# First attention of a transformer-like kernel: softmax divided after the product with the values, the last 16 keys' softmax once for all heads, bias rows spread by matrix products

### Which function is being tuned?

```python
# x: 16 x 112 x 512, ctx_1024: 16 x 375 x 256; H = 16 heads of HD = 32
def _L0_xattn_ref(x, y, ...):
    y_dca, y_main = y[:, -16:, :], y[:, :-16, :]          # the last 16 keys, the other 359
    kv_dca = (y_dca @ Wkv_dca + bkv_dca).reshape(b, 16, 2, H, HD)
    k_dca = _ln(kv_dca[:, :, 0], kn_dca_w, kn_dca_b); v_dca = kv_dca[:, :, 1]
    q = _ln((x @ Wq + bq).reshape(b, s1, H, HD), qn_w, qn_b)
    kv = concatenate([y_main @ Wk + bk, y_main @ Wv + bv], -1).reshape(b, s2, H, 2 * HD)
    k, v = _ln(kv[..., :HD], kn_w, kn_b), kv[..., HD:]
    ctx = _attn(q, k, v) + _attn(q, k_dca, v_dca)         # two softmaxes, summed
    return ctx @ Wo + bo
x = x + _L0_xattn_ref(_layernorm(x), ctx_1024, ...)       # the phase that the diff touches
x = x + _L0_ffn_ref(...); x = x + _L1_xattn_ref(...); x = x + _L1_ffn_ref(...)
```

### What does the change do?

The block that made the identity is gone, and its three instructions stand at the head of the attention's GpSimd program. Key weights are loaded and centred in two halves. The bias rows (keys, queries, last keys) are loaded as one row on one partition and spread by products with a row of ones into three banks, which ACT copies out; the value biases are added to the transposed output as a column. In the loop ACT writes undivided exponentials of 359 columns; the reciprocal sums of four heads are widened, transposed by PE, copied by ACT and multiplied into the product with the values. ACT takes all copies of transposed probabilities and of values. The last 16 keys' scores for all 32 heads are 8 products into one bank, with one softmax of 112 x 512, 4 transposes and 8 products. The weights for the queries are loaded ahead of those for the values.

```diff
-def phase_constants(nc, ident, neg_half):
...
-    UB, EB, WARM = 8, 7, 16
+    WARM, WARM_MORE = 12, 4
...
-            sp.dma_start(wk[:, :, :], A["a0_wk"].rearrange("(t p) n -> p t n", p=P)).then_inc(w_k, 16)
+            sp.dma_start(wk[:, 0, :], A["a0_wk"][0:P, :]).then_inc(w_k[0], 16)
             sp.dma_start(pre.ctxT[0][:, :, 0, :], A["ctxT"][:, :, 0, :]).then_inc(pre.ctxT_in[0], 16)
-            sp.dma_start(x_all[:, 0, :], A["x"][0]).then_inc(first_in, 16)
+            sp.dma_start(wk[:, 1, :], A["a0_wk"][P:2 * P, :]).then_inc(w_k[1], 16)
+            sp.dma_start(x_all[:, 0, :], A["x"][0]).then_inc(x_in, 16)
+            sp.dma_start(wq[:, :, :], ...).then_inc(w_q, 16)
             sp.dma_start(wv[:, :, :], ...).then_inc(w_v, 16)
-            sp.dma_start(wq[:, :, :], ...).then_inc(w_q, 16)
...
-            for b in range(B):
-                sp.dma_start(vals[KR - ND:KR, b, KT - 1, :], vd[b * ND:(b + 1) * ND, :]).then_inc(vd_patch, 16)
...
-            act.dma_start(bias[:, 0:2 * D], A["a0_bias"][0:2 * D].partition_broadcast(P)).then_inc(first_in, 16)
+            act.dma_start(rows_in[:, :], A["a0_bias"][0:3 * D].unsqueeze(0)).then_inc(rows_loaded, 16)
...
-            act.dma_start(bq, A["a0_bias"][2 * D:3 * D].partition_broadcast(P)).then_inc(params_late, 16)
-            act.dma_start(bd[0:DR, :], A["a0_bias"][3 * D:5 * D].partition_broadcast(DR)).then_inc(params_late, 16)
...
+            def exp(n):
+                act.wait_ge(maxes, n + 1)
+                if n >= 4:
+                    act.wait_ge(pts, n - 3)
+                act.activation(probs[:, n % 4, 0:NM], scores_bank(n)[0:S, 0:NM], ACT.Exp, bias=nmax[:, n % 4:n % 4 + 1],
+                               accum_out=sums[:, n:n + 1]).then_inc(exps, 1)
...
+            def take_rT(i, src):
+                if i:
+                    act.wait_ge(o_done, i)
+                act.activation(rT[:, :], src, ACT.Copy).then_inc(rT_out, 1)
...
-                act.activation(scores_bank(n)[0:S, NM:KV], scores_bank(n)[0:S, NM:KV], ACT.Exp, bias=nmax[:, h % 4, 1:2],
-                               accum_out=sums[:, h % 4, 1:2]).then_inc(exps, 1)
...
+            def group_sums(i):
+                dve.wait_ge(exps, G * i + G)
+                link(dve.reciprocal(rsum[:, :], sums[:, G * i:G * i + G]))
+                dve.tensor_copy(r_wide[:, :].rearrange("p (j d) -> p j d", j=G), rsum[:, :].unsqueeze(2).broadcast_to([S, G, HD0])).then_inc(rsums, 1)
+
+            def o_out(i):
...
+                dve.tensor_tensor(o_part[:, :], obank[:, 0:S], rT[:, :], ALU.mult).then_inc(o_done, 1)
+                dve.wait_ge(o_done, i + 1)
+                dve.tensor_tensor(oT[:, b, g, :], o_part[:, :], oD[:, b, g, :], ALU.add).then_inc(oT_ready, 1)
...
-                    dve.reciprocal(rsum[:, h % 4, :], sums[:, h % 4, :]).then_inc(rsums, 1)
...
-                    dve.tensor_scalar(probs[:, h % 4, 0:NM], scores_bank(n)[0:S, 0:NM], rsum[:, h % 4, 0:1], None, ALU.mult)
-                    dve.tensor_scalar(probs[:, h % 4, NM:KV], scores_bank(n)[0:S, NM:KV], rsum[:, h % 4, 1:2], None, ALU.mult).then_inc(pnorms, 1)
...
+            for i, (dst, rows) in enumerate(((sbank[0], P), (sbank[1], S), (obank, DR))):
+                pe.matmul(dst[0:rows, :], ones[:, 0:rows], rows_in[:, i * D:(i + 1) * D], start=True, stop=True).then_inc(units, 1)
+            keep_warm(pe, ptbank, ident, WARM_MORE)
...
-            for half in range(2):
-                for c in range(CT):
-                    ins = pe.matmul(sbank[half][0:DR, :], dcaT[:, c, :], wd[:, c, half * D:(half + 1) * D],
...
+            for c in range(CT):
+                ins = pe.matmul(obank[0:DR, :], dcaT[:, c, 0:DR], wd[:, c, 0:D], start=c == 0, stop=c == CT - 1)
...
+                        if h == 1:
+                            pe.wait_ge(d_by_dve, D_RAW)
+                            for c in range(CT):
+                                ins = pe.matmul(obank[:, :], dcaT[:, c, DR:DR + P], wd[:, c, D:2 * D], ...)
...
+                        if h == 0:
+                            pe.wait_ge(d_by_dve, D_OWN_KEYS)
+                            for g in range(NG):
+                                for k in range(B):
+                                    ins = pe.matmul(tbank[0:S, place:place + G * ND], q_all[:, k, g, :], ...)
...
+                        if h == 4:
+                            for g in range(NG):
+                                ins = pe.transpose(tbank[:, g * S:(g + 1) * S], dexp[:, g * P:(g + 1) * P], ident[0:S, 0:S])
+                        if h == 5:
+                            for k in range(B):
+                                for g in range(NG):
+                                    ins = pe.matmul((wbank if k else tbank)[:, g * S:(g + 1) * S], vd_own[half, g, :], pdT[half, g, :], ...)
```

More of the change, by code:

```diff
@@ L143, in phase_attention0 @@
 def phase_attention0(nc, A, pre, ident, neg_half, x_all):
     SCALE = float(HD0) ** -0.5
-    UB, EB, WARM = 8, 7, 16
-    SPARE = (8, 10, 12)
-    KEYS, TOKENS, QUERIES, VALUES = (1, 2, 3), 4, (5, 6), ((6, 8, 7), (5, 7, 8))
-    KEYS_OUT, QUERIES_OUT, VALUES_OUT = (1, 2, 3), (4, 5), ((5, 7, 6), (4, 6, 7))
+    WARM, WARM_MORE = 12, 4
+    TO_PROJ = (B - 1) * H - 2
+    HEADS, GROUPS = B * H, B * NG
+    VORDER = (0, 2, 1)
     with ExitStack() as ctx:
         sb, bank, sem = tools(nc, ctx, "a0")
[L160 to L164, removed]
+        wq_flat, wd_flat = sb("wq", [P, DT * D]), sb("wd", [P, CT * 2 * D])
+        wq, wd = wq_flat[:, :].rearrange("p (t n) -> p t n", t=DT), wd_flat[:, :].rearrange("p (t n) -> p t n", t=CT)
+        wk, wv, wo = sb("wk", [P, CT, D]), sb("wv", [P, CT, D]), sb("wo", [P, DT, D])
+        ones = sb("ones", [1, P])
+        bias, bo = sb("bias", [P, 3, D]), sb("bo", [S, D])
+        bk, bq, bdk = (bias[:, i, :] for i in range(3))
+        columns = sb("columns", [P, 6 + 2 * NG])
@@ L185, in phase_attention0 @@
         ctxT = pre.ctxT[0]
[L187 to L197, removed]
+        set_up = sem("set_up")
+        MADE = 4
@@ new lines, in phase_attention0 @@
+        kq_hi, kq_split = sem("kq_hi"), sem("kq_split")
+        rows_loaded, cols_loaded, x_in = sem("rows_loaded"), sem("cols_loaded"), sem("x_in")
+        w_k = [sem(f"w_k{c}") for c in range(CT)]
+        w_q, w_d, w_v, w_o = (sem(n) for n in ("w_q", "w_d", "w_v", "w_o"))
+        centred, bias_out = sem("centred"), sem("bias_out")
+        units, trs = sem("units"), sem("trs")
+        proj_out = [sem("proj0_out"), sem("proj1_out")]
+        q_cen, squared, msqs, rooted, inverted, normed = (sem(n) for n in ("q_cen", "squared", "msqs", "rooted", "inverted", "normed"))
@@ new lines, in phase_attention0 @@
+        keys_ready, q_affine, q_ready = (sem(n) for n in ("keys_ready", "q_affine", "q_ready"))
+        Q_AFFINE, Q_FIRST = (1, 3), 2
+        scores, maxes, exps, rsums, pts, pt_done, rT_out, pvs, o_done, oT_ready = (sem(n) for n in (
+            "scores", "maxes", "exps", "rsums", "pts", "pt_done", "rT_out", "pvs", "o_done", "oT_ready"))
+        wos, xn_ready, x_biased, x_done = (sem(n) for n in ("wos", "xn_ready", "x_biased", "x_done"))
+        d_by_pe, d_by_dve, d_by_act = (sem(n) for n in ("d_by_pe", "d_by_dve", "d_by_act"))
@@ L303, in _ @@
                     if h == 8:
-                        pool.tensor_tensor(x_all[:, b, :], x_all[:, b, :], bo[0:S, :], ALU.add).then_inc(x_biased, 1)
+                        pool.wait_ge(w_o, 32)
+                        pool.tensor_tensor(x_all[:, b, :], x_all[:, b, :], bo[:, :], ALU.add).then_inc(x_biased, 1)
+                    if ahead and h == 9:
+                        normalise_last_keys()
                     if ahead and h >= 12:
@@ L330, in square, with take_values @@
+            def take_values(i, b):
+                t = VORDER[i]
+                act.wait_ge(units, VALUES[b][i])
+                rows = value_rows(t)
+                act.activation(vals[0:rows, b, t, :], proj[t // 2][0:rows, :], ACT.Copy).then_inc(proj_out[t // 2], 1)
             def square(k, b):
+                rows = unit_rows[k]
                 if k < KT:
-                    act.wait_ge(unit_v, EB * b + KEYS_OUT[k])
+                    act.wait_ge(proj_out[k % 2], proj_use(b, k // 2 + 1))
@@ L348, in exp @@
[L348 to L359 removed]
+                    act.wait_ge(q_cen, b + 1)
@@ L361, in root @@
+                act.activation(sq[0:rows, k % 2, :], cen[0:rows, k, :], ACT.Square, scale=HD0 ** -0.5).then_inc(squared, 1)
             def root(k):
@@ L364, in root, with chunk, pt_out @@
                 act.activation(rstd[0:unit_rows[k], k, :], msq[0:unit_rows[k], k, :], ACT.Sqrt).then_inc(rooted, 1)
-            act.activation(sums[:, 2, 0:1], ident[0:S, 0:1], ACT.Sqrt, scale=0.0)
+            def chunk(c, b):
+                act.wait_ge(trs, CHUNKS_T[b][c])
+                act.activation(keysT[:, c, :], chunk_bank(c, b)[:, 0:NM], ACT.Identity, bias=kb, scale=kw).then_inc(keys_ready, 1)
+            def exp(n):
```

(210 more changed lines are left out.)

468 lines of the change are left out of this document (272 added, 196 removed).

### What did one profiled run look like?

How to read it: one execution, slowest core, us unless ns; L and a number is a source line. 1 busy time by engine, 2 the same in 40 slices (tenths; PEclk the granted TensorE clock), 3 DMA queues, 4 the chain that set the end, 5 groups by cost and what they waited for, 6 DMA issues and landing times. The chain is left out here.

```text
span 387.5 us, 6183 instructions; the slowest of 8 cores (384.1 to 387.5 us)
## 1 busy us (share of the span) xinstructions
PE 346.5 (89%) x2095; PEld 267.5 (69%) x2095; DVE 259.7 (67%) x634; ACT 198.8 (51%) x693; POOL 129.5 (33%) x163
## 2 busy tenths in 40 slices
PE   5599889889969998989999999999787879999996
PEld 5234444555547766778788878888676659999974
DVE  0568887887956876849766676657666256899510
ACT  1024654785745757659565566466354124575300
POOL 1034195469105562323445473214004031700000
PEclk9699999999999999999999999999999999999999
DMA  5982797000000007300810030102059425000000
GB/s 122 251 291 61 218 244 130 2 3 0 3 1 3 0 0 191 136 2 0 273 44 13 0 108 3 54 2 104 5 137 323 181 77 215 0 2 3 0 19 30
DMA packets 17170, 31.47 MB, mean 81 GB/s; under 512 B 4722, under 2 KB 5234, under 8 KB 17140
## 3 DMA queue, kind: packets, MB, share of 16 engines
q1 hardware_dynamic: 16372, 30.13, 26.3%
q10 hardware_dynamic: 768, 0.95, 0.9%
HBM read 30.56 MB, written 0.46 MB: 80 GB/s over the span
## 5 line engine op out<-in xcount | busy, mean ns | idle before, releaser
L932 POOL TENSOR_TENSOR a_msq<-a_msq,a_eps 125x4 f32<-125x4 f32 (+1 forms) x32 | 13.0, 408 | 83.9 <-ACT a_squares L974 83.9
L974 ACT ACTIVATE a_squares<-a_proj 125x128 bf16<-125x128 f32 (+1 forms) x112 | 29.6, 291 | 10.6 <-PE a_proj L1309 10.6
L934 POOL TENSOR_TENSOR a_root<-a_msq,neg_half 125x4 f32<-125x4 f32 (+1 forms) x32 | 32.6, 1017 | 2.5
L1150 DVE TENSOR_TENSOR a_probsT_lo<-a_pt,a_probsT_hi 125x336 fp32r<-125x336 f32 x31 | 15.5, 500 | 23.0 <-ACT a_probsT_hi L1005 23.0
L1005 ACT ACTIVATE a_probsT_hi<-a_pt 125x336 fp32r<-125x336 f32 x31 | 14.5, 469 | 29.2 <-PE a_m L1309 23.9
L652 PEld LDWEIGHTS a_pt<-ident,a_probs 112*125 112x125 f32 x96 | 13.6, 187 | 20.3 <-DVE a_probs L563 17.7
L1119 DVE TENSOR_TENSOR a_kn<-a_proj,a_root 125x512 f32<-125x512 f32 (+1 forms) x28 | 19.3, 688 | 8.4 <-POOL a_root L934 8.4
L974 ACT ACTIVATION_READ_ACCUMULATOR a_squares<-a_proj 125x1 f32 (+1 forms) x112 | 24.7, 224 | 0.0
L652 PE MATMUL a_pt<-ident,a_probs 112*125 112x112 f32 x96 | 17.0, 286 | 5.9 <-DVE a_probs L563 3.7
L996 ACT ACTIVATE a_probs<-a_s,a_nmax 112x375 f32<-112x375 f32 x32 | 19.0, 596 | 4.1 <-DVE a_nmax L1138 4.1
L1357 PE MATMUL a_pt<-ident,a_probs 112*125 112x112 f32 x93 | 16.2, 283 | 5.5 <-DVE a_probsT_lo L1150 5.5
(11 more groups left out here) (404 smaller groups left out, 1135.6 us busy)
## 6 DMA issues: line engine op xcount, KB each, us to landing
pre_wq_loaded<-in_L_xattn_Wq SPq DMA_DIRECT2D x4, 1024.0 KB, 10.2
a_wo_loaded<-in_L_xattn_Wo SPq DMA_DIRECT2D x4, 1024.0 KB, 7.8
pre_late_w_gate_loaded<-in_L_ffn_W_gate SPq DMA_DIRECT2D x1, 2752.0 KB, 15.7
pre_late_w_up_loaded<-in_L_ffn_W_up SPq DMA_DIRECT2D x1, 2752.0 KB, 21.9
f_w_down_loaded<-in_L_ffn_W_down SPq DMA_DIRECT2D x1, 2560.0 KB, 10.6
pre_wk_loaded<-in_L_xattn_Wk SPq DMA_DIRECT2D x4, 512.0 KB, 6.5
a_wv<-in_L_xattn_Wv SPq DMA_DIRECT2D x4, 512.0 KB, 4.9
a_wq<-in_L_xattn_Wq SPq DMA_DIRECT2D x1, 1024.0 KB, 16.4
```

What stands on the lines that cost most here:

```text
L934: pool.tensor_tensor(root[0:rows, m % 4, :], msq[0:rows, m % 4, :], neg_half[0:rows, :].broadcast_to([rows, G]), ALU.pow).then_inc(roots, 1)
L974: ins = act.activation(squares[0:rows, m % 4, cols], unit_bank(m)[0:rows, cols], ACT.Square, scale=SCALE, accum_out=msq[0:rows, m % 4, j:j ...
L1150: dve.tensor_tensor(probsT[1][:, :, n % G, :].bitcast(FP32R), pt_bank(n)[0:KR, 0:KT * S].rearrange("p (t s) -> p t s", t=KT), probsT[0][:, ...
```

### How long did it take before?

| what | before |
| --- | --- |
| median of 3 runs | 390.4 us |
| span of the profiled execution, slowest core | 387.5 us (cores 384.1 to 387.5) |
| busy over the span | PE 89%, DVE 67%, ACT 51%, POOL 33% |
| first product of the keys | 13.75 us |
| first scores | 39.36 us |
| last instruction of the first attention ends | 113.03 us |
| granted TensorE clock, 8 to 16 us and 16 to 24 us | 0.78 and 0.79; 1.00 from 24 us on |
| DMA share, 8 to 16 us and 16 to 24 us | 0.95 and 0.99 |

### What was expected?

DVE was taken to be no longer a limit of the loop, with PE's own work at 61 of 73.7 us before, 66 after. Head 8.3 us less and loop about 2 less made 10.3 less, 380 us; predicted 380.5, range 375 to 386.5.

### Did it help?

Slower: a run takes 0.81% more time than it did.

The changed kernel takes 394.47 us (median of 21 executions; before, 390.7 in 21). The ratio to the kernel before is 1.0081, interval 1.0059 to 1.0103: slower by 0.8%, where 2.5% faster was forecast.

What follows compares the result with a forecast made beforehand.

Steps and rivals of the forecast that it cites:

- Head, 8.3 us less: Up to the first scores: keys' products 3.4 us earlier, low-clock stretch 1.5 shorter, no wait for the last keys' chain 3.4.
- Nothing behind the attention waits for loads: After the first attention: no waiting for loads, so what the change saves or loses there should reach the end unchanged.
- PE's added products, about 5.5 us: Loop: value product 1.8 us, last keys' scores, transposes and mixes 3.3, transposed sums 1.2, less 0.8 for narrower scores.
- Losing DVE's waits gives back more than this adds: Loop: DVE loses 26 us of work; the waits regained outweigh PE's added 5.5 us, ending the loop about 2 us shorter.
- only the head's had: Clock term, before the keys' products: PE idles less, so the low-clock stretch should shorten by about 1.5 us.
- The strongest other way, 394 us: PE limits the loop, added work and stalls on sums cost 7 us, head gains only 3; slower given 0.04.

### Why was the prediction wrong?

The main cause of the measured outcome: the head gained 7.3 us, nearly as forecast, and the loop behind it grew by more. PE, already the loop's limit, was given the last keys' work, and the long waits that this work and the widened sums put on PE's in-order queue were followed by a fall of its clock on the cores that set the time. On the slowest core the loop went from 73.7 to 84.5 us. Of these 10.9 us, 5.2 went away when PE was kept busy in its waits and the clock stayed at 1.00, and 5.6 stayed. The end of the attention moved from 113.0 to 116.6 us, 3.5 us later; the time rose by 0.8%, some 3.2 us.

- Head, 8.3 us less: near in its sum, 7.3 us, and a little off in its parts. First scores came at 39.36 us before and at 32.03 after on the slowest cores (30.72 on the best). The keys started 2.4 us earlier and not 3.4; at a clock that was low for less of them they took 7.20 us instead of 8.18, 1.0 us less where 1.5 was forecast; the stretch from the end of the queries' product to the first scores shrank by 4.0 us where 3.4 was forecast. The keys could not start earlier because PE, at its lower clock, was busy until then with the bias products and the identity products put ahead of them. On a core of another run whose clock stood at 1.00 there, with the same head, they started 4.0 us earlier.
- Nothing behind the attention waits for loads: right. From its end to the end of the span it is 274.2 to 274.5 us before and 274.1 to 274.7 after, over all cores.
- PE's added products, about 5.5 us: about right. PE's busy time in the loop rose from 65.3 to 71.6 us on a core with only the short fall of the clock; from its granted clock (0.93 and 0.64 in two windows of 4 us) I estimate 1.7 us of that to be the clock and 4.6 the products. They are paid: leaving out the 20 products of the last keys' softmax took 3.6 us of PE's busy time and 3.9 us of loop away at an equal clock. And with PE's waits filled by products that compute nothing and GpSimd's weight splitting held back, so that the clock stayed up, the kernel still took 388.5 us; without anything of the last keys in its loop it took 382.2.
- "Losing DVE's waits gives back more than this adds", so that the loop would end 2 us shorter: this is the step that failed. It asked for over 7 us back, and took the loop's time without PE work, some 12.7 us by my count of PE's own work, for waits on DVE. The profile's waits for DVE's divided probabilities were 3.7 us in all. They went, and 4.1 us came: 1.7 for GpSimd's normalisation of the last keys, 1.2 for DVE's last probabilities, 1.2 for the widened sums. PE's time outside busy was 8.4 us before and 8.8 after, so nothing came back.
- The clock in the loop had no term in the sum; only the head's had. Before, it is 1.00 from 20 us on. After the change it falls behind these waits: at 67 to 73 us on all cores, and from 87 to 97 us on three of eight, where it stands at 0.50, TensorE's 1.2 GHz level, while PE has full work. Products of the identity in the waits, and nothing else, kept it at 1.00 there and gave 389.2 and 389.6 us. That is the share of the clock: 5.2 us of the loop and 4 to 5 us of the time, since a fall of the clock near 296 us, of open cause, then took 1.2 us back. The Trainium skill, page "TensorE: Matmul & The Clock Gate", Part 1, says that the throttled state is the default and activity lifts it; the trace agrees on core 5, 0.50 behind a stretch with PE busy 2.00 of 4 us and 1.00 where filler made it 3.65 of 4. Two other cores had PE busy 1.84 of the same 4 us and kept 1.00, so the busy time of that stretch alone does not say which core falls.
- Not in the sum either: an operation of 0.23 us that takes 1.7. DVE's copy of the widened sums and its division of the last probabilities go from SBUF to SBUF, and GpSimd was splitting weights. With the splitting held back, they took 0.23 and 0.69 us instead of 1.74 and 1.55, and the long low stretch was gone on every core (388.8 to 389.4 us). The Trainium skill, page "SBUF — State Buffer", section "Who interferes with whom", calls the port pair that DVE and GpSimd share an exclusive lock: a DVE copy in a two-port mode that comes second is blocked for GpSimd's whole instruction. The trace agrees: with all of the last keys' work out of the loop, a copy begun at 74.94 us ended at 78.85, GpSimd's operation, begun at 74.26, at 78.76.
- The strongest other way, 394 us, gave the right time by partly wrong terms: it had the head at 3 us and the loop at 7 more, where they were 7.3 less and 10.9 more on the slowest core.

What stays open: why some cores ride over the same waits with the clock at 1.00. In the changed kernel five of eight do at 83 to 87 us, and without any last keys in the loop one core of eight kept it behind the same wait of 2.38 us. Whether the waits go away when the last keys' transposes and products stand later in PE's queue was not run. Nor was the undivided softmax alone, with the last keys as before; without any last keys in the loop, the loop was 71.7 us at full clock, 1.9 us less than before.

### What carries over to other kernels?

Where PE is busy 89% of a stretch, as here, read what relieving DVE can give back from PE's waits for DVE (3.7 us here), not from DVE's busy time (14 to 15 us less here). Work put on PE is then paid in full (3.9 us of loop for 3.6 us of products here), and where PE's queue asks for a result of a chain over other engines before it is there, the price is the wait and, on some cores, the clock afterwards. Before a short operation from SBUF to SBUF is put on PE's path, look at what GpSimd does at that moment.

### What did the runs show of the hardware?

- Waits of 1.2 us each, close together, cost more afterwards than in themselves: 2.4 us of waits at 83 to 87 us, then the lower clock level from 87 to 97 us. Fifteen products that compute nothing made a kernel 4 to 5 us faster (392.9 to 394.8 us without, 389.2 and 389.6 with them).
- The clock falls behind the same waits on some cores and not on others (0.50 on three, 1.00 on five at 88 to 92 us). With eight cores and the slowest one counting, a fall that a few of them take is taken by the program: each of 21 executions had at least one core with a mean clock of about 0.97 and a span of 391.1 us or more.
- A 112x128 copy on DVE took 0.23 us alone and 1.74, 2.41 and 3.91 us beside GpSimd's subtractions of 2.7, 2.4 and 4.5 us. Maxima that DVE took from PSUM in the same stretches stayed at 0.52 us.
- Holding GpSimd's work back moved the collisions to the next such DVE operations (2.32 and 2.41 us at 97 to 103 us); it did not remove them.
- A fall of the clock can come back later in the program: with the loop's waits filled, six of eight cores had a low clock near 296 us and took 275.3 to 275.9 us from the end of the attention to the end, the two others 274.0 and 274.1.
